# Softmax scaling on ScalarE, TensorE group steps written out, and the second norm split up in a four-layer attention kernel

### Which function is being tuned?

```python
res = x
h = _layer_norm(x, ln1_scale, ln1_offset)
x = res + _cross_attention(h, xf_1, wq1, bq1, wk1, bk1, wv1, bv1, wo1, bo1, bias_k1, bias_v1)
res = x
h = _layer_norm(x, ln2_scale, ln2_offset)
x = res + _cross_attention(h, xf_2, wq2, bq2, wk2, bk2, wv2, bv2, wo2, bo2, bias_k2, bias_v2)
# in _cross_attention, per batch b and head h:
logits = jnp.einsum('bqhk,bthk->bhqt', qh, kh) / scale
weights = jax.nn.softmax(logits, axis=-1)
ctx = jnp.einsum('bhqt,bthk->bqhk', weights, vh).reshape(b, q_len, H * K)
return ctx @ wo + bo
# _layer_norm: (x - mean) / sqrt(var + eps) * scale + offset
```

### What was edited?

TensorE alone walks groups 1 to 63 written out (`unrolled=True`); the other engines keep their loops. The scaling of the probabilities goes from VectorE to ScalarE in every window but those of groups 29 to 33 and the last: VectorE makes the reciprocal, ScalarE waits for it and then scales two tiles of 128x128 right behind its exponentials. In the windows that prepare the second attention, moments are taken two rows at a time in steps 0 and 1, the Newton steps give way to one GpSimd power with -0.5, the rows are normalized two at a time in steps 2 and 3, and GpSimd adds the row bias row by row instead of four rows at once.

```diff
@@ -301,7 +301,7 @@
     return pair + k // GROUPS
 
-def over_groups(engine, window, between):
+def over_groups(engine, window, between, unrolled=False):
 
@@ -321,15 +321,19 @@
     between(0)
     window(0, 0, 0, True, False, True)
     between(1)
-    looped(1, last // 2 - span + 1)
-    fixed(last // 2 - span + 1, last // 2 + span + 1)
-    looped(last // 2 + span + 1, last - span + 1)
-    fixed(last - span + 1, last)
+    if unrolled:
+        fixed(1, last)
+    else:
+        looped(1, last // 2 - span + 1)
+        fixed(last // 2 - span + 1, last // 2 + span + 1)
+        looped(last // 2 + span + 1, last - span + 1)
+        fixed(last - span + 1, last)
     window(last, span, last // GROUPS - 2, False, True, False)
 
 SECOND = PAIRS * GROUPS
 SPLIT_STEPS = 9
+SECOND_STEPS = 1 + GROUP
 
 def second_group(g, back):
@@ -338,6 +342,16 @@
 
     n = g - (SECOND - GROUPS + 1 + back) if isinstance(g, int) else -1
     return n if 0 <= n < GROUPS else None
+
+
+def second_steps(g):
+
+    return GROUPS * statistics_steps(GROUP) + GROUPS + (2 * GROUP + 1) * g
+
+
+def scaled_by_vector(g, following):
+
+    return not following or second_group(g, 0) is not None or second_group(g, 1) is not None
 
 def over_steps(engine, window):
@@ -472,6 +486,7 @@
 
     x = sbuf(outer, "x", [P, B, D])
     zero = sbuf(outer, "zero", [P, 1])
+    minus_half = sbuf(outer, "minus_half", [P, 4])
     ident = sbuf(outer, "ident", [P, P])
     norm_rows = sbuf(outer, "norm_rows", [P, SLOTS, D])
     stats = Statistics(
@@ -536,7 +551,6 @@
         probs_t = [sbuf(scope1, f"probs_t{k}", [P, BANK]) for k in range(8)]
         all_ones = probs[0][:, 0:P]
         ones = sbuf(scope1, "ones", [P, HN])
-        minus_half = sbuf(scope1, "minus_half", [P, 4])
         minus_big = sbuf(scope1, "minus_big", [P, 1])
         inverse = sbuf(scope1, "inverse", [P, 2, HN])
         heads_out = [sbuf(scope1, f"heads_out{k}", [P, D]) for k in range(2)]
@@ -931,7 +945,7 @@
                     if not core and carry and b == 0:
                         turn_hidden(0)
 
-            over_groups(pe, window, last_group)
+            over_groups(pe, window, last_group, unrolled=True)
 
         def turn_placed(b):
             pe.wait_ge(packed.placed, 2 * (b + 1))
@@ -1458,6 +1472,11 @@
                             last = act.activation(probs0[:, b, h, :], wide_scores[b % 2][:, h * KEYS0:(h + 1) * KEYS0], ACT.Exp,
                                                   bias=neg_max0[:, b, h:h + 1], accum_out=sums0[:, b, h:h + 1])
                         last.then_inc(exp_ready, 1)
+                        if not scaled_by_vector(g, following):
+                            act.wait_ge(softmax_chain, ss + 1)
+                            for h in range(2):
+                                last = act.activation(probs0[:, b, h, 0:P], probs0[:, b, h, 0:P], ACT.Copy, scale=inverse0[:, b, h:h + 1])
+                            last.then_inc(probs_ready, 1)
                     if turns:
                         slot = (k if b else k - 1) // GROUPS % 2
                         act.wait_ge(heads_ready, ss)
@@ -1783,16 +1802,29 @@
 
             r = GROUPS + g
-            chain = Chain(dve, split_chain, NORM_GROUP * r + GROUPS)
-            if b == 1:
-                dve.wait_ge(rows_normed, GROUP * r)
-                dve.wait_ge(x_added, 2 * (SECOND - GROUPS + g) + 2 + ADD_CREDIT)
-                moments(dve, chain, group_rows(g), stats, idle)
-            elif b == 2:
-                chain.steps = 2 * GROUP
-                inverse_root(dve, chain, stats.rstd[:, :], stats.mean_var[:, :, 1], stats.shifted[:, :], stats.work[:, :])
+            chain = Chain(dve, split_chain, second_steps(g))
+            if b < 2:
+                if b == 0:
+                    dve.wait_ge(rows_normed, GROUP * r)
+                chain.steps = SLOTS * b
+                dve.wait_ge(x_added, 2 * (SECOND - GROUPS + g) + 1 + b + ADD_CREDIT)
+                for k in range(SLOTS * b, SLOTS * (b + 1)):
+                    chain.mark(dve.bn_stats(stats.sums[:, k, :], x[:, GROUP * g + k, :]))
+                if b:
+                    chain.join()
+                    dve.sem_inc(idle, 1)
+                    for k in range(GROUP):
+                        chain.mark(dve.bn_aggr(stats.mean_var[:, k, :], stats.sums[:, k, :]))
+                    chain.join()
+                    chain.mark(dve.tensor_scalar(stats.shifted[:, :], stats.mean_var[:, :, 1], EPS, None, ALU.add))
             else:
-                normalize_group(r, g)
+                half = b - 2
+                if half == 0:
+                    dve.wait_ge(preparation_steps, SPLIT_STEPS * (PAIRS + 1) + SECOND_STEPS * g + 1)
+                dve.wait_ge(normed_turned, DC * r if g == 0 else DC * (r - 1) + half + 1)
+                for k in range(SLOTS * half, SLOTS * (half + 1)):
+                    dve.tensor_scalar(wide_rows[:, k, :], x[:, GROUP * g + k, :], stats.mean_var[:, k, 0:1], stats.rstd[:, k:k + 1],
+                                      ALU.subtract, ALU.mult).then_inc(rows_normed, 1)
 
         def split_normed(g):
 
@@ -1859,13 +1891,14 @@
                         dve.tensor_reduce(neg_max0[:, b, :], wide_scores[b % 2][:, 0:2 * KEYS0].rearrange("p (h k) -> p h k", h=2),
                                           X_AXIS, ALU.max, negate=True).then_inc(max_ready, 1)
 
-                        chain = Chain(dve, softmax_chain, ss)
                         dve.wait_ge(exp_ready, ss + 1)
-                        chain.link(dve.reciprocal(inverse0[:, b, :], sums0[:, b, :]))
-                        for h in range(2):
-                            last = dve.tensor_scalar(probs0[:, b, h, 0:P], probs0[:, b, h, 0:P], inverse0[:, b, h:h + 1], None,
-                                                     ALU.mult)
-                        last.then_inc(probs_ready, 1)
+                        dve.reciprocal(inverse0[:, b, :], sums0[:, b, :]).then_inc(softmax_chain, 1)
+                        if scaled_by_vector(g, following):
+                            dve.wait_ge(softmax_chain, ss + 1)
+                            for h in range(2):
+                                last = dve.tensor_scalar(probs0[:, b, h, 0:P], probs0[:, b, h, 0:P], inverse0[:, b, h:h + 1], None,
+                                                         ALU.mult)
+                            last.then_inc(probs_ready, 1)
                     if following and b == 0:
                         copy_queries(gg + 1, k + 1, 0)
                     if following and b == 3:
@@ -1887,7 +1920,7 @@
                         dve.wait_ge(out_ready, done)
                         dve.wait_ge(x_added, done - 8 + ADD_CREDIT)
                         if b == 3 and second_group(g, 3) is not None:
-                            dve.wait_ge(preparation_steps, SPLIT_STEPS * (PAIRS + 1) + second_group(g, 3) + 1)
+                            dve.wait_ge(preparation_steps, SPLIT_STEPS * (PAIRS + 1) + SECOND_STEPS * (second_group(g, 3) + 1))
                         dve.tensor_tensor(rows, rows, out_bank[:, :].rearrange("p (b d) -> p b d", b=2), ALU.add).then_inc(x_added, 1)
                     if following and b == 0:
                         copy_queries(gg + 1, k + 1, 1)
@@ -1895,7 +1928,7 @@
                         copy_values(gg + 1, k + 1, 0)
                     if core and not carry:
                         first_bias(b)
-                    if ended is not None and b:
+                    if ended is not None:
                         norm_second(ended, b)
                     if core and not following:
                         first_hidden(b)
@@ -2377,22 +2410,42 @@
         chain.link(pool.memset(ident[:, :], 0.0))
         chain.link(pool.affine_select(out=ident[:, :], in_=ident[:, :], compare_op=ALU.not_equal, fill=1.0, base=0,
                                       pattern=[[-1, P]], channel_multiplier=1))
-        pool.sem_inc(weights_split, 1)
-
-        def second_low(g):
-
-
+        pool.memset(minus_half[:, :], -0.5).then_inc(weights_split, 1)
+
+        def second_root(g):
+
+
+            pool.wait_ge(weights_split, 1)
+            pool.wait_ge(split_chain, second_steps(g) + 2 * GROUP + 1)
+            pool.tensor_tensor(stats.rstd[:, :], stats.shifted[:, :], minus_half[:, :], ALU.pow).then_inc(preparation_steps, 1)
+
+        def second_bias(g, half):
+            for b in range(SLOTS * half, SLOTS * (half + 1)):
+                row = GROUP * g + b
+                pool.wait_ge(rows_normed, B + row + 1)
+                pool.tensor_tensor(x[:, row, :], x[:, row, :], row_bias[:, 1, :], ALU.add).then_inc(preparation_steps, 1)
+
+        def second_low(g, half):
             r = GROUPS + g
-            rows = x[:, GROUP * g:GROUP * (g + 1), :]
-            if g == 0:
-                pool.wait_ge(small_loaded, small_count)
-            pool.wait_ge(rows_normed, GROUP * (r + 1))
```

(33 more changed lines are left out.)

### Where does the old version spend its time?

The page is one execution under the profiler, slowest core; times in us unless marked ns, Lnnn a source line. Parts: engine busy times, 40 slices in busy tenths (PEclk is TensorE's granted clock), DMA queues, the critical chain, the costliest instruction groups (busy, mean ns, idle before and its releaser), DMA issues. The chain is left out here.

```text
span 2347.0 us, 52234 instructions
## 1 busy us (share of the span) xinstructions
PE 2174.9 (93%) x17289; PEld 1764.0 (75%) x17289; DVE 1728.5 (74%) x4512; ACT 1445.8 (62%) x4026; POOL 723.8 (31%) x1013
## 2 busy tenths in 40 slices
PE   5999999998899999998898999879999989899998
PEld 4898989997799889998886666456666669666664
DVE  6666666667766666666758999678777676799986
ACT  3554545554555555555656777657787866487875
POOL 2111111102311111010304565367777730244410
PEclk8999999999999999999998999889999999799999
DMA  5001110101010100000200000100000000000001
GB/s 131 24 24 25 23 25 16 44 24 24 9 38 24 22 9 18 23 1 1 71 0 14 10 11 8 38 8 2 4 14 18 16 8 3 8 11 9 9 4 37
DMA packets 72953, 47.27 MB, mean 20 GB/s; under 512 B 29232, under 2 KB 71600, under 8 KB 72752
## 3 DMA queue, kind: packets, MB, share of 16 engines
q1 hardware_dynamic: 72752, 44.62, 7.4%
HBM read 41.45 MB, written 2.10 MB: 19 GB/s over the span
## 5 line engine op out<-in xcount | busy, mean ns | idle before, releaser
L2018 DVE TENSOR_REDUCE maxima<-bank 128x2 f32<-128x512 f32 x512 | 332.9, 682 | 31.3 <-PE bank L1035 29.4
L1600 ACT ACTIVATE probs_t<-bank 128x512 f32<-128x512 f32 x512 | 282.2, 601 | 65.1 <-PE bank L1026 63.8
L1453 ACT ACTIVATE wide_probs_t<-bank 128x256 f32<-128x256 f32 x256 | 98.2, 384 | 301.9 <-PE bank L897 299.6
L1458 ACT ACTIVATE wide_probs<-bank,wide_neg_max 128x129 f32<-128x129 f32 x512 | 183.7, 364 | 122.3 <-DVE wide_neg_max L1859 118.2
L2373 POOL TENSOR_TENSOR wide_columns<-wide_pair_columns,zero 128x8 f32<-128x8 f32 x16 | 3.3, 204 | 741.2 <-DVE x L1891 698.3
L1465 ACT ACTIVATE wide_heads_high<-bank,wide_columns 128x128 fp32r<-128x128 f32 x512 | 159.8, 364 | 86.9 <-PE bank L911 85.3
L1864 DVE RECIPROCAL wide_inverse<-wide_sums 128x2 f32<-128x2 f32 x256 | 42.5, 166 | 225.6 <-ACT wide_probs L1458 225.6
L1866 DVE TENSOR_SCALAR wide_probs<-wide_probs,wide_inverse 128x128 f32<-128x128 f32 x512 | 178.7, 391 | 9.0
L1878 DVE SCALAR_TENSOR_TENSOR wide_heads_low<-bank,wide_columns,wide_heads_high 128x128 fp32r<-128x128 f32 x512 | 155.1, 345 | 35.4 <-ACT wide_heads_high L1465 30.5
L1035 PE MATMUL bank<-k_packed,q_packed 32*128 32x256 f32 x1024 | 174.2, 339 | 4.9 <-ACT q_packed L1585 2.7
L1026 PE MATMUL bank<-q_packed,k_packed 32*128 32x256 f32 x1024 | 168.0, 333 | 8.3 <-ACT probs_t L1600 7.7
(11 more groups left out here) (310 smaller groups left out, 6774.5 us busy)
## 6 DMA issues: line engine op xcount, KB each, us to landing
cn<-in_ctx SPq DMA_DIRECT2D x48, 128.0 KB, 2.0
wide_pair_weights<-in_L_xattn_wq SPq DMA_DIRECT2D x16, 256.0 KB, 2.9
wide_pair_weights<-in_L_xattn_wk SPq DMA_DIRECT2D x16, 256.0 KB, 3.2
wide_pair_weights<-in_L_xattn_wv SPq DMA_DIRECT2D x16, 256.0 KB, 3.6
wide_pair_weights<-in_L_xattn_wo SPq DMA_DIRECT2D x16, 256.0 KB, 3.4
q_packed<-max_rows SPq DMA_DIRECT2D x256, 4.0 KB
wide_ctx_rows<-in_ctx SPq DMA_DIRECT2D x4, 512.0 KB, 7.0
x<-in_x SPq DMA_DIRECT2D x4, 512.0 KB, 8.0
```

What stands on the lines that cost most here:

```text
L1458: last = act.activation(probs0[:, b, h, :], wide_scores[b % 2][:, h * KEYS0:(h + 1) * KEYS0], ACT.Exp, bias=neg_max0[:, b, h:h + 1], accum ...
L1600: act.activation(probs_t[j % 8][:, :], shifted_bank[j % 2][:, :], ACT.Exp, bias=0.0).then_inc(s.exp_ready, 1)
L2018: dve.tensor_reduce(maxima[pack // 2][:, b, pack % 2, :], head_scores[packed_scores(1 - u, j)][:, :].rearrange("p (a k) -> p a k", a=UNITS ...
```

### What were the times without the change?

| what | value |
|---|---|
| time, median of three runs | 2353.54 us (2351.44 to 2357.08) |
| the profiled execution | 2348.71 us, span 2347.0 us |
| TensorE matmul, VectorE, ScalarE, GpSimd busy, whole span | 93%, 74%, 62%, 31% |
| 200 to 400 us: TensorE, VectorE, ScalarE, GpSimd busy of 200 | 190.98, 130.93, 100.96, 28.25 us |
| 900 to 1100 us: the same | 197.42, 134.01, 106.75, 20.13 us |
| 540 to 600 us: the same, of 60 | 51.01, 47.66, 29.46, 12.20 us |
| 58 to 1165 us: TensorE waited for VectorE's scaling (L1866), in the list of waits | 32.1 us, 26 times, longest 2.6 |
| one scaling by VectorE (L1866), 200 to 500 us: least, median, most | 279, 286, 1317 ns |

### What did the forecast say?

TensorE bounds both attentions, so only ending its waits counts: 10 (jumps) + 15 (scaling) + 8 (preparation) = 33 us, less some 2 for query copies, 31 of 2353.5; predicted 2322 us, between 2312 and 2341.

### Did it help?

Change in run time: -1.7%.

The changed kernel takes 2313.49 us (median of four runs, 2308.63 to 2315.65) against 2352.74 us for the kernel before in the same session: a ratio of 0.9827, 95% interval 0.9807 to 0.9847. That is 39 us less; 31 were forecast, and the time lies inside the range of 2312 to 2341.

A forecast was written before the change was run, and what follows sets the result against it.

The forecast's parts named there:

- The scaling that met GpSimd: Once in four groups VectorE's scaling beside GpSimd's splitting takes 1.3 instead of 0.29 us and TensorE waits: 15 us.
- the ten waits: TensorE's 1.26 us wait for VectorE's slow scaling, once in four groups, counted ten times within the 15 us.
- The 2.6 us that the forecast took back at the start: One TensorE wait of 2.6 us at the start for the slow scaling, counted within the 15 us.
- The 2 us set aside for slowed query copies: Query copies, still on VectorE beside GpSimd, would show some 2 us of waits instead, taken off the 33 us.
- The loop's jump: TensorE's hardware loop: two jumps at 4.4 us and one of about 1, some 10 us saved by written-out groups.
- The preparation: Four groups preparing the second attention take 20.8 us each against 16.1; 2 us a group saved, 8 together.
- no new wait would come in most steps: ScalarE's heads shift some 0.4 us; turned probabilities are wanted about 1.5 us after the reciprocal, so most steps gain no wait.
- The forecast's "0.37 us": In the kernel before, ScalarE's heads were said to start 0.37 us after the reciprocal begins.
- The opposite case: ScalarE's chain makes TensorE wait 0.2 us in some 230 steps: 46 us, giving 2368 us; chance of slower 0.05.

### Why was the prediction right, and which terms it sized too small?

The main cause of the gain: TensorE bounds both attentions and its own work did not change (2174.9 us busy before, 2175.6 after), so the 41 us by which the attentions end earlier (1123.89 to 1082.93 us) are waits taken away. They are of three kinds, and the first, VectorE's scaling held up beside GpSimd, gave about 22 of the 41.

- **The scaling that met GpSimd, forecast 13 us net, measured about 22.** With this part alone put back, so that VectorE scales everywhere, the kernel took 2331.0 us instead of 2313.5 and the attentions ended 23.6 us later. Each undisturbed block (four groups, 16 steps, one pair of heads) took 64.36 instead of 62.74 us. With ScalarE scaling only in the one group of four in which GpSimd splits weights, such blocks lasted 62.67 us. So VectorE's load as such costs nothing; what cost was the meeting, which delays two neighbouring steps of sixteen. Beside GpSimd two tiles took VectorE 2.19 us (0.48 alone), while ScalarE took 0.70 in either case. The Trainium skill says in "SBUF — State Buffer", section "SBUF: two separate sides", that VectorE and GpSimd share a port pair as an exclusive lock: an operation of VectorE in a 2-port mode, or with two inputs in SBUF against a GpSimd operation that reads SBUF, and a GpSimd operation exclude each other, and whichever starts first holds the pair for its whole instruction; ScalarE never waits on anyone. The trace agrees: VectorE's two tiles end just behind GpSimd's second instruction (468.73 and 468.65 us), and ScalarE's 464 scalings all took 0.39 to 0.41 us.
- **Where that term was sized too small.** The forecast counted the ten waits that the timeline showed, at the 1.26 us in their brackets. A meeting really costs 1.62 us by the length of the blocks: some 1.48 in the step with the bracket, which starts only at the modelled end of the last matmul, and 0.14 in the step ahead, too short for a bracket. And three more blocks had the same wait, covered by the pause of the loop's jump. Over the ten steady blocks the part gave 15.5 us (25.5 less 10.0 for the jumps), around the preparation another 3.3 and at the end of the attentions 3.5. The 2.6 us that the forecast took back at the start came only to some 0.3. The first 140 us are 0.1 us longer than before, 0.4 of it ahead of the first scores. TensorE now waits for ScalarE's scaling there, 1.64, 0.64, 0.50 and 0.47 us, and once 0.63 for its copy of the keys. The 2 us set aside for slowed query copies were not needed in the steady blocks.
- **The loop's jump, forecast 10 us, measured 10.0.** With the scaling on VectorE in both kernels, writing TensorE's groups out brought the three blocks with a jump from 68.82, 68.77 and 65.46 to 64.35, 64.37 and 64.38 us. On top of the changed scaling it is worth more: with TensorE's loops put back into the changed kernel the blocks grew by 6.6, 5.5 and 3.4 us and the attentions by 15.3; the kernel took 2323.5 us. Two waits in one pause cost less than the two apart.
- **The preparation, forecast 8 us, measured 10.4 to 10.6.** Groups there went from 20.8 to 18.5 us, 2.3 each where I took 2, and what came in the groups at the edges was not counted. With the old preparation put back alone the kernel took 2321.6 us. With only the inverse root put back on VectorE it took 2317.2, and the attentions ended 8.9 us later, so the early root is needed for most of this gain. In the kernel before the root took 3.1 us of VectorE in three of the four groups, not the 2.5 that the forecast took; 1.0 of that was one small instruction held beside GpSimd (1.16 us instead of 0.16), the same kind of meeting as in the scaling. The new order on GpSimd leans on the early root: with the root late, TensorE waited 2.19 us a group for the low halves.

That no new wait would come in most steps held: between 140 and 520 us TensorE shows none, though ScalarE went from 101 to 137 us busy of 200. ScalarE's two tiles took 0.70 us against the 0.62 assumed. The forecast's "0.37 us" from the reciprocal to ScalarE's heads is not what its row shows: they start 309.63 - 309.08 = 0.55 us after the reciprocal begins. After the change they start 0.80 us after it, and nothing waited for that. The opposite case, a wait of ScalarE's chain in every step (2368 us), thus did not occur; the slack from reciprocal to turning, 450.11 - 448.54 = 1.57 us, covered the hop.

One loss stands against these gains. The last stretch of the attentions took 25.2 us (1057.75 to 1082.93) where it took 23.5 before (1100.42 to 1123.89). The granted clock was 0.50, the level of 1.2 GHz, between 1071 and 1076 us after, and 1.00 between 1110 and 1120 us before; four products of the turned probabilities took 1.22 us instead of 0.71. TensorE waited in this stretch in both kernels, so which part of the change brings it about, if any, is open. The sum closes: 10.0 + 15.5 + 3.3 + 10.4 + 3.5 - 0.1 - 1.7 = 40.9 of 40.96 us.

So the three kinds of wait were right, and the attentions gained 10 us more than the 31 that were forecast. The time stayed in the range by 1.5 us only. The medians fell by 39.3 us; the profiled span fell by 35.0, since the stages behind the attentions, which have the same work, took 1229.1 us in this profile and 1223.1 before.

### What carries over to other kernels?

An operation of VectorE that meets GpSimd's work can be slow only in a few of its calls, so its mean hides it: look at the longest call and at what GpSimd does then, and move it to an engine whose times stay the same there, as ScalarE's 0.70 us did. Size a wait by the distance between equal events of two periods, with and without it, and not by the idle time in its row; and look for waits that another pause covers, since removing either alone gives less than both. In a normalization that is threaded through a busy loop, a chain of small dependent instructions can go to an engine that idles, but its result then has to come early enough for what queues behind it there.

### What did the runs show of the hardware that was not expected?

- A pause was followed by a lower clock. At the jump in the kernel before, TensorE paused 2.39 and 1.54 us, and the 512-wide matmuls behind it took 0.63 us instead of 0.40. The granted clock was 1.00 from 202 to 206 us, 0.50 (1.2 GHz) from 206 to 209 and 0.93 from 209 to 212. Timeline of the kernel before, and the stretch of the lower clock:

```profile
206.12 0.80 PE L776 MATMUL bank<-wide_normed_high,wide_weights_low 128*128 128x512 f32 x1 [1.54 <-issue]
206.72 0.63 PE L774 MATMUL bank<-wide_normed_high,wide_weights_high 128*128 128x512 f32 x1
```

```profile
206.00:209.00 3.00, 2.88 (x9) 2.50 (x10) 0.89 (x2) 0.00 (x0) 0.00 (x0) 0.50 0.93 295
```

- VectorE's own loop jump showed no pause in the changed kernel and pauses of 3.08 and 3.05 us in one with nearly the same VectorE program (ScalarE scaling in one group of four).
- A stage that nobody touched varied with the clock granted in it. From the feed-forward's first product to the end the seven profiles took 1220.6 to 1229.1 us. Stretches of the kernel before, the first 320 us of it (span; busy time of TensorE's matmuls and weight loads, VectorE, ScalarE and GpSimd; granted clock, DMA share, GB/s):

```profile
1123.90:1243.90 120.00, 109.02 (x846) 105.41 (x847) 76.92 (x197) 69.41 (x132) 25.81 (x36) 0.94 0.13 35
1243.90:1443.90 200.00, 189.62 (x1933) 122.53 (x1937) 185.33 (x431) 151.46 (x314) 107.22 (x215) 0.97 0.04 11
```

The same stretches after:

```profile
1082.90:1202.90 120.00, 110.42 (x840) 106.77 (x840) 76.73 (x193) 69.08 (x131) 24.59 (x33) 0.91 0.13 35
1202.90:1402.90 200.00, 190.07 (x1902) 121.93 (x1905) 184.12 (x425) 149.32 (x310) 107.58 (x215) 0.95 0.04 11
```

The granted clock was 0.94 and 0.97 before, 0.91 and 0.95 after, with fewer matmuls done in the same time (2779 and 2742). Of the other profiles, the two with the longest rest (1228.2 and 1226.6 us) had 0.91 and 0.94 there, and the two with 0.93 and 0.97 took 1223.5 and 1220.6. Whether the faster attentions bring this about or it is chance can't be told from one profile of each; it is why the experiments are read by their blocks and not by their medians alone.
